# Graph layer with routed experts on one core: the node update's division on ScalarE, its addition on VectorE, load rings of eight tiles

**Profiler page.** The page is one execution under the profiler, slowest core; times in us unless marked ns, Lnnn a source line. Parts: engine busy times, 40 slices in busy tenths (PEclk is TensorE's granted clock), DMA queues, the critical chain, the costliest instruction groups (busy, mean ns, idle before and its releaser), DMA issues. The chain is left out here.

```text
span 1831.5 us, 39280 instructions
## 1 busy us (share of the span) xinstructions
PE 1495.9 (82%) x8645; PEld 1214.0 (66%) x8646; DVE 1314.4 (72%) x3567; ACT 446.3 (24%) x1664; POOL 1080.0 (59%) x1206
## 2 busy tenths in 40 slices
PE   1999964888879798889879787888776994699996
PEld 1788843676767676667767676767666883466664
DVE  5566645787878787878878787877767997555553
ACT  0121222222222222223223232322222330122221
POOL 3000006777777777777777777777737883444442
PEclk9999976999999999989899899999995555799998
DMA  4344316888888888888888888888868997333331
GB/s 153 107 134 132 133 56 194 240 245 244 236 244 259 245 243 260 250 248 251 254 261 256 250 270 242 271 260 251 265 147 254 275 276 255 116 124 118 124 117 46
DMA packets 137809, 380.31 MB, mean 208 GB/s; under 512 B 23504, under 2 KB 27602, under 8 KB 137132
## 3 DMA queue, kind: packets, MB, share of 16 engines
q0 software_dynamic: 76608, 252.16, 47.3%
q1 hardware_dynamic: 53036, 95.10, 15.9%
q10 hardware_dynamic: 7776, 28.32, 4.4%
HBM read 323.47 MB, written 54.70 MB: 206 GB/s over the span
## 5 line engine op out<-in xcount | busy, mean ns | idle before, releaser
L811 PE MATMUL msg_ps_sum<-msg_message,msg_hot 128*128 128x260 f32 x3328 | 840.7, 407 | 134.4 <-DVE msg_message L676 65.1
L632 POOL DMA_INDIRECT msg_rows<-node_table,msg_index x840 | 801.4, 954 | 239.7 <-issue 227.0
L811 PEld LDWEIGHTS msg_ps_sum<-msg_message,msg_hot 128*128 128x128 f32 x3328 | 647.7, 201 | 246.5 <-issue 146.6
L676 DVE TENSOR_TENSOR msg_message<-msg_rows,msg_ps_chain 128x2048 f32<-128x2048 f32 x208 | 473.1, 2275 | 0.0
L725 ACT COPY msg_stage<-logit 128x48 bf16 x848 | 194.4, 231 | 133.7 <-issue 65.1
L658 DVE TENSOR_SCALAR msg_hot<-lane,step_dst 128x128 f32<-128x128 f32 x856 | 193.1, 296 | 0.0
L266 PE MATMUL nod_ps_v<-proj,nod_xT 128*128 128x264 f32 x784 | 187.0, 393 | 0.0
L266 PEld LDWEIGHTS nod_ps_v<-proj,nod_xT 128*128 128x128 f32 x784 | 148.6, 195 | 23.8
L731 ACT ACTIVATE msg_ps_chain<-msg_z 128x32 f32<-128x32 f32 x210 | 42.2, 201 | 495.0 <-DVE msg_z L670 455.2
L796 PEld LDWEIGHTS msg_ps_chain<-msg_stage,msg_hotT 128*128 128x128 bf16 x2544 | 91.2, 96 | 98.4 <-issue 67.6
L796 PE MATMUL msg_ps_chain<-msg_stage,msg_hotT 128*128 128x16 bf16 x2544 | 95.7, 170 | 55.8 <-ACT msg_stage L725 52.0
(11 more groups left out here) (180 smaller groups left out, 1403.2 us busy)
## 6 DMA issues: line engine op xcount, KB each, us to landing
msg_dst_wide<-dst_rows ACTq DMA_DIRECT2D x54, 512.0 KB
msg_rows<-node_table,msg_index POOLq DMA_INDIRECT x840
node_table<-nod_row SPq DMA_DIRECT2D x49, 260.0 KB, 2.1
sums<-msg_out SPq DMA_DIRECT2D x49, 260.0 KB, 4.1
upd_agg<-sums SPq DMA_DIRECT2D x49, 260.0 KB, 3.6
x_rows<-upd_row SPq DMA_DIRECT2D x49, 257.0 KB, 4.0
nod_xt<-in_x SPq DMA_DIRECT2D x48, 256.0 KB, 2.7
upd_xt<-in_x SPq DMA_DIRECT2D x48, 256.0 KB, 4.6
```

The source lines that it names most:

```text
L632: pool.indirect_dma_start(out=rows[:, r, j], out_offset=None, in_=table, in_offset=bass.IndirectOffsetOnAxis(ap=index[:, r, j:j + 1], axis ...
L676: dve.tensor_tensor(message[:, b, :, 0:D].rearrange("p g (h f) -> p g h f", h=H), rows[:, q, :, 0:D].rearrange("p g (h f) -> p g h f", h=H ...
L811: ins = pe.matmul(ps_sum[:, half * BANK:][:, bass.ds(at, SUM // 2)], hot[:, q, j], message[:, q % 2, j, half * (SUM // 2):(half + 1) * (SU ...
```

**Old kernel.**

| What | Value |
|---|---|
| time, median of 3 runs | 1829.53 us (1829.08 to 1830.35) |
| the profiled execution: time, span | 1833.32 us, 1831.5 us |
| node update: first and last division (L934), 49 in all | from 1378.46 us to 1519.12 us |
| from 1420 to 1450 us, busy of 30 us: VectorE, TensorE, POOL, ScalarE | 27.50, 27.31, 24.33, 9.25 us |
| the same stretch: granted TensorE clock, DMA share, rate | 0.50 of full, 0.91, 277 GB/s |

**Reference program.**

```python
# x 6250 x 512, 100000 edges sorted by dst; 8 heads of 64
feat = layernorm(x)
feat_src, feat_dst, feat_v = (feat @ W + b for each).reshape(N, 8, 64)
e = leaky_relu(el[src] + er[dst], 0.2)            # el, er: feat_src . attn_l, feat_dst . attn_r
exp_e = exp(e - e_max[dst])
denom = segment_sum(exp_e, dst)
rst = segment_sum(feat_v[src] * (exp_e / max(denom[dst], 1e-16)), dst)
x = x + rst.reshape(N, 512)                       # the node update
xn = layernorm(x)
logits = xn @ Wr + br                             # router, 8 experts, top 1
out = x + (relu(xn @ W1[e] + b1[e]) @ W2[e] + b2[e])   # e: the chosen expert; its gate is 1
```

**Change tried.** ScalarE multiplies the sums by the inverted denominators, in eight instructions of 64 columns with a scale per partition; VectorE adds x directly ahead of the moments; POOL has no work in this phase. The rings of the loaded tiles hold eight tiles, and the loads are issued five tiles ahead; VectorE, ScalarE and TensorE keep their pipelines, and the loops of all but TensorE are unrolled by eight.

```diff
@@ -872,12 +872,13 @@
 
 def node_update_phase(nc, c, x, sums, x1_rows, Wr, br):
 
+    R = 8
     with ExitStack() as ctx:
         sb, ps, sem = tensors(nc, ctx, "upd")
         wr = sb("wr", [P, KC, NX])
         brb = sb("brb", [P, NX])
-        agg = sb("agg", [P, 4, SUM])
-        xt = sb("xt", [P, 4, D])
+        agg = sb("agg", [P, R, SUM])
+        xt = sb("xt", [P, R, D])
         den = sb("den", [P, 2, H])
         rst = sb("rst", [P, 2, D])
         stats = sb("stats", [P, 2, 6])
@@ -888,7 +889,7 @@
         ps_t = [ps(f"t{i}", [P, D]) for i in range(2)]
         ps_r = [ps(f"r{i}", [P, NX]) for i in range(2)]
         weights_in = sem("weights_in")
-        tile_in = [sem(f"tile_in{i}") for i in range(4)]
+        tile_in = [sem(f"tile_in{i}") for i in range(R)]
         row_out = [sem(f"row_out{i}") for i in range(4)]
         den_ready, averaged = sem("den_ready"), sem("averaged")
         added, moments, std_ready, xn_ready = sem("added"), sem("moments"), sem("std_ready"), sem("xn_ready")
@@ -903,7 +904,7 @@
             sp.dma_start(brb[:, :], br.rearrange("(o n) -> o n", o=1).broadcast_to([P, NX])).then_inc(weights_in, 16)
 
             def load(i, r):
-                wait(sp, added, i - 3)
+                wait(sp, added, i - R + 1)
                 n = NLAST if isinstance(i, int) and i == NT - 1 else P
                 sp.dma_start(agg[:, r], sums[bass.ds(i * P, P), :]).then_inc(tile_in[r], 16)
                 sp.dma_start(xt[0:n, r], x[bass.ds(i * P, n), :]).then_inc(tile_in[r], 16)
@@ -913,32 +914,17 @@
                 sp.dma_start(x1_rows[bass.ds(i * P, P), :], row[:, r]).then_inc(row_out[r], 16)
 
             def step(i, r, k):
-                if exists(i + 3):
-                    load(i + 3, (r + 3) % 4)
+                if exists(i + 5):
+                    load(i + 5, (r + 5) % R)
                 if not isinstance(i, int) or i > 0:
                     store(i - 1, (r + 3) % 4)
 
-            for i in range(3):
+            for i in range(5):
                 load(i, i)
-            tiles(sp, None, NT, 4, step)
+            tiles(sp, None, NT, R, step)
             store(NT - 1, (NT - 1) % 4)
             for r in range(4):
                 sp.wait_ge(row_out[r], 16 * -(-(NT - r) // 4))
-
-        @block.gpsimd
-        def _(pool):
-            def add_mean(i, r, k):
-
-                s = r % 2
-                pool.wait_ge(den_ready, i + 1)
-                pool.tensor_tensor(rst[:, s].rearrange("p (h f) -> p h f", h=H),
-                                   agg[:, r, 0:D].rearrange("p (h f) -> p h f", h=H),
-                                   den[:, s].unsqueeze(2).broadcast_to([P, H, HD]), ALU.mult).then_inc(averaged, 1)
-                pool.wait_ge(averaged, i + 1)
-                wait(pool, row_out[r], 16 * k)
-                pool.tensor_tensor(row[:, r, 0:D], xt[:, r], rst[:, s], ALU.add).then_inc(added, 1)
-
-            tiles(pool, None, NT, 4, add_mean)
 
         @block.vector
         def _(dve):
@@ -949,15 +935,20 @@
 
                 s = r % 2
                 dve.wait_ge(tile_in[r], 32 * (k + 1))
+                wait(dve, averaged, i - 1)
                 link(dve.tensor_scalar(den[:, s], agg[:, r, D:SUM], 1e-16, None, ALU.max))
                 dve.reciprocal(den[:, s], den[:, s]).then_inc(den_ready, 1)
 
-            def find_moments(i, r):
+            def add_mean(i, r, turn):
+
                 s = r % 2
+                dve.wait_ge(averaged, i + 1)
+                wait(dve, row_out[r % 4], 16 * turn)
+                dve.tensor_tensor(row[:, r % 4, 0:D], xt[:, r], rst[:, s], ALU.add).then_inc(added, 1)
                 dve.wait_ge(added, i + 1)
-                link(dve.bn_stats(stats[:, s], row[:, r, 0:D]))
+                link(dve.bn_stats(stats[:, s], row[:, r % 4, 0:D]))
                 carry_wait(dve, c)
-                dve.bn_aggr(row[:, r, D:XROW], stats[:, s]).then_inc(moments, 1)
+                dve.bn_aggr(row[:, r % 4, D:XROW], stats[:, s]).then_inc(moments, 1)
 
             def normalise(i, r):
                 s = r % 2
@@ -973,26 +964,36 @@
 
             denominator(0, 0, 0)
             denominator(1, 1, 0)
-            find_moments(0, 0)
+            add_mean(0, 0, 0)
             denominator(2, 2, 0)
-            find_moments(1, 1)
+            add_mean(1, 1, 0)
             normalise(0, 0)
 
             def step(i, r, k):
                 if exists(i + 3):
-                    denominator(i + 3, (r + 3) % 4, k + (r + 3) // 4)
+                    denominator(i + 3, (r + 3) % R, k + (r + 3) // R)
                 if exists(i + 1):
                     normalise(i + 1, (r + 1) % 4)
                 if exists(i + 2):
-                    find_moments(i + 2, (r + 2) % 4)
+                    add_mean(i + 2, (r + 2) % R, R // 4 * k + (r + 2) // 4)
                 if not isinstance(i, int) or i > 0:
                     keep_routes(i - 1, (r + 1) % 2)
 
-            tiles(dve, link, NT, 4, step)
+            tiles(dve, link, NT, R, step)
             keep_routes(NT - 1, (NT - 1) % 2)
 
         @block.scalar
         def _(act):
+            def average(i, r):
+
+                s = r % 2
+                act.wait_ge(den_ready, i + 1)
+                wait(act, added, i - 1)
+                for h in range(H):
+                    ins = act.activation(rst[:, s, h * HD:(h + 1) * HD], agg[:, r, h * HD:(h + 1) * HD], ACT.Identity,
+                                         scale=den[:, s, h:h + 1])
+                ins.then_inc(averaged, 1)
+
             def root(i, r):
                 act.wait_ge(moments, i + 1)
                 act.activation(std[:, r % 2], row[:, r, D + 1:XROW], ACT.Sqrt, bias=c.eps[:, 0:1]).then_inc(std_ready, 1)
@@ -1002,17 +1003,22 @@
                 wait(act, routed, i - 1)
                 act.copy(xT[:, s], ps_t[s][:, :]).then_inc(copied, 1)
 
+            average(0, 0)
+            average(1, 1)
             root(0, 0)
+            average(2, 2)
             root(1, 1)
             copy(0, 0)
 
             def step(i, r, k):
+                if exists(i + 3):
+                    average(i + 3, (r + 3) % R)
                 if exists(i + 2):
                     root(i + 2, (r + 2) % 4)
                 if exists(i + 1):
                     copy(i + 1, (r + 1) % 2)
 
-            tiles(act, None, NT, 4, step)
+            tiles(act, None, NT, R, step)
 
         @block.tensor
         def _(pe):
```

**Predicted.** VectorE was taken to pace the update stage, with ScalarE about as loaded after the change. Terms of -3.3 us pace, -3 us last wait and +2 us filling gave -4.3 us: 1825.2 us, 8 times in 10 within 1818 to 1843.

**After the run.** The kernel now needs 0.5% less time.

The changed kernel took 1825.69 us (median of 15 runs, 1819.24 to 1834.56), the kernel before 1837.49 us (15 runs, among them the three of the table above). The ratio on record is 0.995, with a 95% interval of 0.9931 to 0.9969: about 9 us less, between 6 and 13 us. The two medians by themselves lie 11.8 us apart, a ratio of 0.9936, which is inside this interval.

A forecast was written before the change was run, and what follows sets the result against it.

The forecast's parts named there:

- VectorE paces the stage: Update stage before the change: VectorE works back to back, 27.5 of each 30 us, 2.87 us per tile; TensorE waits for xn.
- xn gives back what the addition costs: VectorE, per tile: xn falls from 1.28 to 0.55 us with POOL idle, giving back 0.73 us; the addition costs 0.69 us.
- ScalarE takes 2.5 to 2.95 us per tile, and both engines wait for each other, so 2.80 us: Update stage: eight pieces add 1.6 to 2.1 us to ScalarE's 0.29 + 0.59; with mutual waits, 2.80 us per tile.
- VectorE's own 2.75 us: VectorE per tile after the change: 2.87 - 0.73 - 0.08 + 0.69 us, less a little for loop turns every eighth tile.
- 47 x (2.87 - 2.80) = 3.3 us: Gain over the update stage's 47 tile steps from the pace falling from 2.87 to 2.80 us per tile.
- The last tile's wait goes, -3 us: End of the update stage: loads five tiles ahead should hide VectorE's wait for the last load of x, -3 us.
- Filling the pipe costs 2 us: Start of the update stage: ScalarE takes 2 us against POOL's 1.04, and Sqrt's table load may no longer hide; +2 us.

**Why the prediction was right, and where it was not.**

The main cause of the gain of about 9 us: the update stage fell by 9.6 us, 157.5 to 147.9 us, in two halves that add up. One half is VectorE's shorter step, 2.70 in place of 2.80 us per tile: with POOL idle, xn takes 0.73 us less, which pays for the addition of 0.69 us. The division's and the addition's new places alone, with the rings left at four tiles, took 5.2 us off the stage. The other half is fewer waits for loads and fewer loop turns (steps in which the unrolled loop jumps back): the rings of eight tiles alone, with POOL still at work, took 4.8 us off. Each of these lengths is one execution's; the times of the whole kernel agree with them, with ratios to the kernel before of 0.9977 and 0.9975 for the halves, whose intervals end at 0.9999 and 1.0, and of 0.995 for both.

**VectorE paces the stage: right, before and after.** Between loop turns VectorE's instructions follow one another with no gap above 0.04 us, in 2.80 us per tile before and 2.70 us after. ScalarE shows more busy time after (29.2 of 30 us against 27.6), but with half of its pieces, each twice as wide (21.2 of 30 us), the step stayed at 2.70 us. TensorE shows more as well (28.4 of 30 us), but its weight loads waited for xn in 48 of the 49 tiles, 11.5 us in all. How far a still shorter step of VectorE would get before ScalarE stops it is not shown.

**xn gives back what the addition costs: right.** The prediction read from one xn at the stage's end, where POOL was idle, that xn would fall from 1.28 to 0.55 us. It fell to 546 ns in all 49 tiles, and the addition came at 686 ns where 0.69 us had been forecast. That POOL's work was the reason, and not the data, is shown: with POOL doing the same two operations on buffers of its own beside the changed kernel, xn went back to 1.25 us in the median, the addition from 0.69 to 1.75 us, and the kernel to 1909.7 us. In the kernel before VectorE paid 0.73 us per tile for POOL's division; now it pays about as much for an addition that it does itself. The clamp of the denominator gave back 0.09 us (255 to 165 ns), where some 0.08 us had been forecast. So the moved work is worth only 0.10 us per tile.

The Trainium skill, "SBUF — State Buffer", section "Who interferes with whom", states that an instruction of VectorE in a two-port mode and one of GpSimd, which is POOL, block each other for a whole instruction, the one issued first going ahead; that one with two inputs from SBUF contends with a GpSimd instruction that reads SBUF; and that one with at most one such input, outside the two-port modes, does not contend. The trace agrees: with POOL at work beside the changed kernel the addition, begun 0.12 us after POOL's, ended 0.54 us behind POOL's end, and the two multiplications of POOL that began while VectorE's addition was under way took 1.49 in place of 1.04 us. In the kernel before, the moments, with one input, took 0.68 us in the middle of a POOL addition. For xn the order can't be read: its record starts 0.02 us ahead of POOL's, and xn was the one held.

**ScalarE takes 2.5 to 2.95 us per tile, and both engines wait for each other, so 2.80 us: the second half failed.** ScalarE's pieces of 64 columns stand 0.24 us apart ((2.02 - 0.337) / 7), within the forecast 0.20 to 0.26 us, and eight take 2.02 us, inside the forecast 1.6 to 2.1. With the root and the copy ScalarE fitted into steps of 2.70 us, inside the forecast too (whose upper end, 2.1 + 0.29 + 0.59, adds up to 2.98 and not 2.95 us). But the waits forecast on top of VectorE's own 2.75 us did not come: the profile puts 3.6 us of VectorE's waits in the whole stage down to ScalarE, 1.4 of them at loop turns, and first to last xn, divided by 48, is 2.73 us. The term 47 x (2.87 - 2.80) = 3.3 us was thus too small: over the first 45 steps, ahead of the late last tile, it measures 128.95 - 122.88 = 6.1 us, and 3.9 us of this came with the rings left at four tiles. Nor was all of 2.87 us VectorE's work: it was 2.80 us of plain step, and the rest loop turns and late loads, which belong to the rings.

The Trainium skill, "ScalarE: Activation LUTs", section "What ACT_TABLE_LOAD costs", gives 186 ns + 0.833 ns per column, 93 ns more for an operand per partition, and an overlap of 93 ns between neighbours. An estimate by it is 332 ns for a piece and 239 ns from one to the next; the trace has 337 and 240 ns.

**The last tile's wait goes, -3 us: right.** Before, VectorE stood 3.17 us until the last load of x had landed; with loads five tiles ahead that wait is gone, and with loads three tiles ahead again it was 2.51 us. With the longer lead alone, and POOL still at work, 1.81 us of waiting for POOL came in its place, so that the step of the last load fell only from 5.90 to 3.88 us. Beside the first tile's, the load waits fell from 6.0 to 1.2 us; 3.2 us of this are the last tile's. The other 1.6 us the prediction left out: 1.0 us in two waits at 1394.79 and 1403.51 us, and 0.37 us twice at loop turns.

**Filling the pipe costs 2 us: wrong.** From the stage's first load to the first xn it took 11.50 us before and 11.40 us after. The table load did come into the way (1.28 us at 1383.97 us, and 1.03 us of VectorE's wait behind it and the third tile's pieces), but VectorE had the second tile's addition and moments to do during the load. The forecast set ScalarE's 2 us against POOL's division of 1.04 us alone and left out POOL's addition, 1.26 us on the same path: before, VectorE waited 0.97 and 1.04 us for the first two rows from POOL.

**The sum.** Forecast was -4.3 us; the stage gave -9.6 us, and the runs -0.5% (6 to 13 us). That the forecast 1825.2 us lies within half a us of the measured 1825.69 us is luck: the kernel before had its median at 1829.53 us in the three runs that were known, at 1837.49 us in the 15 beside the changed kernel, and at 1831.31 us in 23 beside the experiments. The direction and the range were right, the size was about half of what was measured: 2.80 us per tile where 2.73 us came, and 2 us of filling that did not come.

**What to carry to other kernels.**

An instruction of VectorE that is slower in one stage than in another should be compared with what POOL does at that moment; moving POOL's work to VectorE can then cost nothing. Whether the engine with the highest busy share sets the pace is answered by taking work from it: ScalarE at 29.2 of 30 us did not. The average distance of two tiles contains loop turns and late loads, and only the plain step tells what the engine needs.

**What the runs showed of the hardware.**

An addition of two 128x512 tiles in SBUF on VectorE took 0.69 us with POOL idle and 1.75 us beside an addition of POOL. POOL's multiplication and addition kept medians of 1.04 and 1.33 us, so nearly the whole price fell on VectorE; where VectorE's addition had begun ahead of POOL's multiplication, in two places, POOL paid too, with 1.49 in place of 1.04 us. VectorE's moments, with one input from SBUF, took 0.68 us beside POOL's addition, and 0.69 us without it. A table load of ScalarE between pieces and a root took 1.32 us from the end of the one to the start of the other: its own 1.28 us and 0.04 us more.
